# Feed-forward scores from two float32r parts in 48 rows, even and odd heads on separate halves of the array

**Trace summary.** How to read it: one execution, slowest core, us unless ns; L and a number is a source line. 1 busy time by engine, 2 the same in 40 slices (tenths; PEclk the granted TensorE clock), 3 DMA queues, 4 the chain that set the end, 5 groups by cost and what they waited for, 6 DMA issues and landing times.

```text
span 3172.3 us, 71028 instructions
## 1 busy us (share of the span) xinstructions
PE 2903.2 (92%) x20799; PEld 1430.3 (45%) x20799; DVE 2417.1 (76%) x4401; ACT 2090.6 (66%) x4155; POOL 1538.9 (49%) x1714
## 2 busy tenths in 40 slices
PE   6759999999999999999666599999999999999993
PEld 4533444444444444443455334444444444444432
DVE  4558888888888888886476688888888888888852
ACT  2316777777777777776566367777777777777771
POOL 2134555555555555552576545555555555555515
PEclk9969999999999999999766699999999999999996
DMA  3134555555555555552011345555555555555522
GB/s 104 47 102 110 125 124 124 124 124 124 124 124 124 124 124 124 123 123 70 16 39 34 105 109 126 124 124 123 123 123 123 124 124 124 124 124 122 123 72 71
DMA packets 257430, 344.99 MB, mean 109 GB/s; under 512 B 63642, under 2 KB 208558, under 8 KB 238894
## 3 DMA queue, kind: packets, MB, share of 16 engines
q1 hardware_dynamic: 257326, 343.62, 45.0%
HBM read 220.25 MB, written 87.30 MB: 97 GB/s over the span
## 4 chain that ended last, share of the span: by engine, by line
PE 82%; POOL 5%; issue 4%; DVE 4%; ACT 2%; DMA 1%; SPq 1%; POOLq 0%; ACTq 0%; DVEq 0%
PE bank L1052 22%; PE bank L1071 22%; PE bank L1078 21%; PE bank L994 3%; PE bank L1014 3%; PE bank L1003 3%; PE bank L1028 3%; PE bank L1025 2%; DVE negm L1491 1%; POOL rstd L675 1%; ACT pt L1292 1%; POOL nodes L807 1%; PE bank L978 0%; SPq L456 0%; DVE arena L1528 0%
## 5 line engine op out<-in xcount | busy, mean ns | idle before, releaser
L1491 DVE TENSOR_REDUCE negm<-bank 128x1 f32<-128x512 f32 x3072 | 1906.7, 683 | 439.4 <-PE bank L1071 438.1
L1292 ACT ACTIVATE pt<-bank 128x512 f32<-128x512 f32 x3072 | 1667.7, 594 | 635.4 <-PE bank L1078 594.9
L1071 PE MATMUL bank<-arena 96*128 96x512 bf16 x3072 | 1180.6, 385 | 31.3 <-DVE negm L1491 26.6
L1078 PE MATMUL bank<-arena 99*128 99x512 bf16 x3072 | 1170.5, 382 | 11.0 <-ACT pt L1292 7.2
L1052 PE MATMUL bank<-pt,va 128*32 128x512 f32 x6144 | 768.2, 604 | 0.0
L745 POOL TENSOR_TENSOR qparts<-qh,unit 128x512 bf16<-128x512 f32 x96 | 99.9, 1041 | 985.9 <-ACT qh L1301 985.9
L1078 PEld LDWEIGHTS bank<-arena 99*128 99x128 bf16 x3072 | 297.7, 97 | 499.3 <-ACT pt L1292 378.4
L1071 PEld LDWEIGHTS bank<-arena 96*128 96x128 bf16 x3072 | 300.0, 98 | 471.1 <-issue 309.6
L1052 PEld LDWEIGHTS bank<-pt,va 128*32 128x32 f32 x6144 | 158.1, 109 | 291.7 <-issue 290.0
L758 POOL TENSOR_TENSOR o_low<-o_low,rcp_rows 128x512 f32<-128x512 f32 x96 | 122.8, 1279 | 97.7 <-DMA rcp_rows<-reciprocals_between 97.7
L994 PE MATMUL bank<-nodes,wqk 128*128 (+2 forms) x576 | 140.7, 329 | 16.3 <-DMA wqk<-projections 16.3
(11 more groups left out here) (169 smaller groups left out, 2799.9 us busy)
## 6 DMA issues: line engine op xcount, KB each, us to landing
arena<-parts_between SPq DMA_DIRECT2D x192, 384.0 KB, 5.6
arena<-parts_between SPq DMA_DIRECT2D x192, 256.0 KB, 5.9
parts_between<-qparts SPq DMA_DIRECT2D x96, 384.0 KB, 8.1
parts_between<-kparts SPq DMA_DIRECT2D x96, 384.0 KB, 2.5
xv<-nodes SPq DMA_DIRECT2D x102, 256.0 KB, 2.4
arena<-parts_between SPq DMA_DIRECT2D x192, 128.0 KB, 6.7
rcp_rows<-reciprocals_between SPq DMA_DIRECT2D x768, 32.0 KB, 1.8
wqk<-projections SPq DMA_DIRECT2D x96, 129.0 KB, 2.1
```

What stands on the lines that cost most here:

```text
L1071: mm(s_ring[((r * H + h) * C + c) % S_BANKS][:, :], stack_q[r][0:ROWS, h, c * P:(c + 1) * P], stack_k[r][0:ROWS, h, :], start=True, stop=T ...
L1078: mm(t_ring[c % T_BANKS][:, :], stack_k[tr_][0:ROWS + PARTS, th, c * P:(c + 1) * P], stack_q[tr_][0:ROWS + PARTS, th, :], start=True, stop ...
L1292: nc.scalar.activation(pt[:, keep(c, tr_, th), :], t_ring[c % T_BANKS][:, :], ACT.Exp, scale=float(DH) ** -0.5).then_inc(exp_done, 1)
L1491: nc.vector.tensor_reduce(out=negm[:, r, c, h:h + 1], in_=s_ring[((r * H + h) * C + c) % S_BANKS][:, :], op=ALU.max, axis=AX.X, negate=Tru ...
```

**Starting point.**

| | before |
|---|---|
| median of 3 runs | 3172.01 us (3166.7 to 3172.71) |
| the profiled execution: its time, its span | 3174.11 us, 3172.3 us |
| PE (TensorE) busy | 2903.2 us, 92% |
| DVE (VectorE) busy | 2417.1 us, 76% |
| ACT (ScalarE) busy | 2090.6 us, 66% |
| POOL (GpSimd) busy | 1538.9 us, 49% |
| busy from 300 to 1300 us of the span (1000 us) | PE 1000.00, DVE 829.14, ACT 739.25, POOL 511.09 us |
| DMA | 344.99 MB, packets busy 45% of 16 engines' span |
| granted clock of TensorE, mean | 0.945 |

**Computes.**

```python
def _mha(q, k, v, wq, wk, wv, wo):
    B, S, d = q.shape
    dh = d // H                                     # H = 8, dh = 16
    qh = (q @ wq).reshape(B, S, H, dh)
    ...
    scores = jnp.einsum('bqhd,bkhd->bhqk', qh, kh) / jnp.sqrt(jnp.asarray(dh, q.dtype))
    attn = jax.nn.softmax(scores, axis=-1)
    ctx = jnp.einsum('bhqk,bkhd->bqhd', attn, vh).reshape(B, S, d)
    return ctx @ wo
for c in range(NUM_NOD):
    ...
    q = ew[c, 0] * (nodes[in_q] @ We[eq] + be[eq])
    k = ew[c, 1] * (nodes[in_k] @ We[ek] + be[ek])
    v = ew[c, 2] * (nodes[in_v] @ We[ev] + be[ev])
    o = _mha(q, k, v, Wq[c], Wk[c], Wv[c], Wo[c])
    nodes[c] = act_w[c] * o + q
```

**Patch.** The two parts are now float32r: the first is the value rounded to that type, the second the rest. Three products of parts (first by first, first by second, second by first) stand in 48 rows of 4-byte values, and the maximum adds 2 rows. Even heads lie in partitions 0 to 63 and odd heads in partitions 64 to 127, so that each score matmul uses one half of the rows of the array. The rows of ones are loaded by DMA instead of set by VectorE.

```diff
-PARTS = 3
-ROWS = 6 * DH
-Q_PARTS = (0, 1, 0, 1, 2, 0)
-K_PARTS = (0, 1, 2, 0, 0, 1)
+PARTS = 2
+ROWS = 3 * DH
+SIDE = P // 2
+Q_PARTS = (0, 0, 1)
+K_PARTS = (0, 1, 0)
...
-    pd = nc.dram_tensor("parts_between", [RING, 2, PARTS, D, S], BF16, kind="Internal").ap()
+    pd = nc.dram_tensor("parts_between", [RING, 2, PARTS, D, S], F32, kind="Internal").ap()
...
+        stacks = sb("stacks", [P, 2 * RING, H // 2, S])
+        stack_one = sb("stack_one", [H // 2 * C, P], F32R)
...
-        qparts, kparts = sb("qparts", [P, PARTS, S], BF16), sb("kparts", [P, PARTS, S], BF16)
+        qparts, kparts = sb("qparts", [P, PARTS, S], F32R), sb("kparts", [P, PARTS, S], F32R)
...
-        mrest = sb("mrest", [P, C, H])
-        mparts = sb("mparts", [P, C, PARTS, H], BF16)
-        mrow = sb("mrow", [PARTS * H, S], BF16)
+        mparts = sb("mparts", [P, C, PARTS, H], F32R)
+        mrow = sb("mrow", [PARTS * H, S], F32R)
...
-        STACK_LOADS = len(part_runs(Q_PARTS)) + len(part_runs(K_PARTS))
+        STACK_LOADS = 2 * (len(part_runs(Q_PARTS)) + len(part_runs(K_PARTS)))
+
+        def of_head(stack, h, rows, lo=0, hi=S):
+
+            return stack[h % 2 * SIDE:h % 2 * SIDE + rows, h // 2, lo:hi].bitcast(F32R)
...
                     for j in range(PARTS):
-                        sp.dma_start(stack_q[r][ROWS + j:ROWS + j + 1, :, :], mrow[j * H:(j + 1) * H, :]).then_inc(m_in, 16)
+                        for side in range(2):
+                            row = side * SIDE + ROWS + j
+                            sp.dma_start(stack_q[r][row:row + 1, :, :], mrow[j * H + side:(j + 1) * H:2, :].bitcast(F32)).then_inc(m_in, 16)
...
+                    if isinstance(u, int) and u < RING:
+                        for row in (ROWS, ROWS + 1, SIDE + ROWS, SIDE + ROWS + 1):
+                            sp.dma_start(stack_k[r][row:row + 1, :, :].rearrange("p a (b c) -> p (a b) c", c=P),
+                                         stack_one[:, :].bitcast(F32)).then_inc(stack_ones, 16)
                     for i, stack, order in ((0, stack_q[r], Q_PARTS), (1, stack_k[r], K_PARTS)):
                         for at_part, part, n in part_runs(order):
-                            sp.dma_start(stack[at_part * DH:(at_part + n) * DH, :, :],
-                                         pd[r, i, part:part + n].rearrange("t (e h) s -> (t e) h s", h=H)).then_inc(stack_in, 16)
+                            for side in range(2):
+                                row = side * SIDE + at_part * DH
+                                sp.dma_start(stack[row:row + n * DH, :, :],
+                                             pd[r, i, part:part + n].rearrange("t (e a g) s -> g (t e) a s", a=H // 2, g=2)[side]).then_inc(stack_in, 16)
...
                         nc.gpsimd.tensor_tensor(mparts[:, :, 0, :], m, unit_m, ALU.mult).then_inc(pool_own, 1)
                         pool.wait_ge(pool_own, n + 1)
-                        nc.gpsimd.tensor_tensor(mrest[:, :, :], m, mparts[:, :, 0, :], ALU.subtract).then_inc(pool_own, 1)
-                        pool.wait_ge(pool_own, n + 2)
-                        nc.gpsimd.tensor_tensor(mparts[:, :, 1, :], mrest[:, :, :], unit_m, ALU.mult).then_inc(pool_own, 1)
-                        pool.wait_ge(pool_own, n + 3)
-                        nc.gpsimd.tensor_tensor(mparts[:, :, 2, :], mrest[:, :, :], mparts[:, :, 1, :],
+                        nc.gpsimd.tensor_tensor(mparts[:, :, 1, :], m, mparts[:, :, 0, :].bitcast(F32),
                                                 ALU.subtract).then_inc(m_split, 1)
...
                         nc.gpsimd.tensor_tensor(parts[:, 0, :], src, unit_s, ALU.mult).then_inc(pool_own, 1)
-                        pool.wait_ge(pool_own, n + 3 * i + 1)
-                        nc.gpsimd.tensor_tensor(src, src, parts[:, 0, :], ALU.subtract).then_inc(pool_own, 1)
-                        pool.wait_ge(pool_own, n + 3 * i + 2)
-                        nc.gpsimd.tensor_tensor(parts[:, 1, :], src, unit_s, ALU.mult).then_inc(pool_own, 1)
-                        pool.wait_ge(pool_own, n + 3 * i + 3)
-                        nc.gpsimd.tensor_tensor(parts[:, 2, :], src, parts[:, 1, :], ALU.subtract).then_inc(done, 1)
+                        pool.wait_ge(pool_own, n + i + 1)
+                        nc.gpsimd.tensor_tensor(parts[:, 1, :], src, parts[:, 0, :].bitcast(F32), ALU.subtract).then_inc(done, 1)
...
-                        last = mm(t_ring[0][0:PARTS * H, c * P:(c + 1) * P], mparts[:, c, :, :].rearrange("p t h -> p (t h)"), identb[:, :],
+                        last = mm(t_ring[0][0:PARTS * H, c * P:(c + 1) * P], mparts[:, c, :, :].rearrange("p t h -> p (t h)"), identr[:, :],
                                   start=True, stop=True)
...
-                                mm(s_ring[((r * H + h) * C + c) % S_BANKS][:, :], stack_q[r][0:ROWS, h, c * P:(c + 1) * P],
-                                   stack_k[r][0:ROWS, h, :], start=True, stop=True).then_inc(s_full, 1)
+                                mm(s_ring[((r * H + h) * C + c) % S_BANKS][:, :], of_head(stack_q[r], h, ROWS, c * P, (c + 1) * P),
+                                   of_head(stack_k[r], h, ROWS), start=True, stop=True).then_inc(s_full, 1)
...
-                                mm(t_ring[c % T_BANKS][:, :], stack_k[tr_][0:ROWS + PARTS, th, c * P:(c + 1) * P],
-                                   stack_q[tr_][0:ROWS + PARTS, th, :], start=True, stop=True).then_inc(t_full, 1)
+                                mm(t_ring[c % T_BANKS][:, :], of_head(stack_k[tr_], th, ROWS + PARTS, c * P, (c + 1) * P),
+                                   of_head(stack_q[tr_], th, ROWS + PARTS), start=True, stop=True).then_inc(t_full, 1)
...
-                    i = {-AHEAD: 0, 0: 1, 1: 2}.get(v)
-                    if i is not None:
-                        dve.wait_ge(k_split, UNITS * f + 1)
-                        if f:
-                            dve.wait_ge(w_full, 2 * B)
-                        else:
-                            dve.wait_ge(x_st, 16 * B)
-                            dve.wait_ge(xt_out, 2 * B)
-                            dve.wait_ge(node_st, 16 * B)
-                        if f and i:
-                            dve.wait_ge(wo_full, 2 * B)
-                        nc.vector.memset(stack_k[i][ROWS:ROWS + PARTS, :, :], 1.0).then_inc(stack_ones, 1)
```

More of the change, by code:

```diff
@@ L11 @@
 I32 = mybir.dt.int32
+F32R = mybir.dt.float32r
 P = 128
@@ L73, in hybrid_kernel @@
         nodes = sb("nodes", [P, SLOTS, B, S])
-        arena = sb("arena", [P, 2 * RING * H * S], BF16)
+        with nc.sbuf_tensor("arena", [P, RING * H * S], F32) as arena:
+            pass
+        stacks = sb("stacks", [P, 2 * RING, H // 2, S])
+        stack_one = sb("stack_one", [H // 2 * C, P], F32R)
         pt = sb("pt", [P, sum(PT_RING), S])
@@ L91, in hybrid_kernel @@
         ident = sb("ident", [P, P])
-        identb = sb("identb", [P, P], BF16)
+        identr = sb("identr", [P, P], F32R)
         ones = sb("ones", [P, P])
@@ L108, in hybrid_kernel @@
         rstd = sb("rstd", [P, 3, C])
-        stack_q = [arena[:, (2 * i) * H * S:(2 * i + 1) * H * S].rearrange("p (h s) -> p h s", h=H) for i in range(RING)]
-        stack_k = [arena[:, (2 * i + 1) * H * S:(2 * i + 2) * H * S].rearrange("p (h s) -> p h s", h=H) for i in range(RING)]
-        af = arena[:, :].bitcast(F32)
+        stack_q = [stacks[:, 2 * i, :, :] for i in range(RING)]
+        stack_k = [stacks[:, 2 * i + 1, :, :] for i in range(RING)]
+        af = arena
         at = [0]
@@ L516, in store_parts @@
                     sp.wait_ge(split, UNITS * f + u + 1)
-                    sp.dma_start(pd[r, i].rearrange("t d s -> d t s"), parts[:, :, :]).then_inc(stored, 16)
+                    sp.dma_start(pd[r, i].rearrange("t d s -> d t s"), parts[:, :, :].bitcast(F32)).then_inc(stored, 16)
                 def load_stacks(u, r):
@@ L667, in _ @@
                 pattern=[[-1, P]], channel_multiplier=1))
-            nc.gpsimd.tensor_copy(identb[:, :], ident[:, :]).then_inc(ident_done, 1)
+            nc.gpsimd.tensor_copy(stack_one[:, :], ones[0:H // 2 * C, :])
+            nc.gpsimd.tensor_copy(identr[:, :], ident[:, :]).then_inc(ident_done, 1)
             nc.gpsimd.memset(va[:, :, :, :, DH:VW], 1.0).then_inc(consts, 1)
@@ L716, in count @@
                     if stage == "m":
-                        return 6 * capped(v, AHEAD) + 3 * (v - 1) + base
-                    return 6 * (v + AHEAD) + 3 * capped(v, 0) + base
+                        return 2 * capped(v, AHEAD) + (v - 1) + base
+                    return 2 * (v + AHEAD) + capped(v, 0) + base
                 def step(v, r):
@@ L770, in ffn_run @@
                 run(pool, step, between)
-                pool_count[0] = base + 9 * UNITS
+                pool_count[0] = base + 3 * UNITS
             over = lambda t: t[:, :].unsqueeze(1).to_broadcast([P, C, D])
@@ L1063, in step @@
                         if live(tu) and th == 0:
```

(6 more changed lines are left out.)

**Effect.** The kernel now needs 3.3% more time.

The kernel became slower: 3276.11 us, median of 4 runs (3267.57 to 3284.14), against 3171.68 us, a ratio of 1.033 with a 95% interval of 1.030 to 1.036.

The account below looks back on a forecast made before the run. VectorE was to replace TensorE as the limit: 22.1 us plus 1.7 of starving gives 23.7 us per unit instead of 26.7. Saving 288 us in 96 units, plus a few at the ends, gave 2880 us, between 2790 and 3040.

Parts of the forecast that it names:

- 288 us were forecast: Whole loop of feed-forward units: 3.0 us saved per unit in 96 units, 288 us in all.
- That TensorE bounds the loop, at 26.7 us per unit: Feed-forward loop before the change: TensorE is the limit, at 26.7 us per unit, 2567 us in 96 units.
- That the scores on the two halves overlap: Score matmuls: a second score and the first one it meets use different halves of the array and overlap.
- That a float32r column streams as fast as a bf16 one: Score matmuls: float32r was taken to stream at bf16's rate per column, an assumption that no profile row showed.
- That a pair of scores therefore takes 0.25 us and TensorE needs 20.5 us per unit: Score pairs in the loop: about 0.25 us instead of 0.44, so TensorE needs about 20.5 us per unit, below VectorE.
- the 12.7 us of the rest: TensorE's time per unit outside the 32 score pairs: values, projections and the node, 12.7 us.
- That VectorE would become the limit and starve 1.7 us per unit: Loop after the change: VectorE limits, starving 1.7 us in value bursts and at row maxima, giving 23.7 us per unit.
- the 22.1 us that the prediction gave to VectorE's own work: VectorE's need per unit in the loop, reductions and other operations together, by busy shares: 22.1 us.
- The rival way, float32r at a quarter of the rate, 4430 us: Score pairs take 0.85 us instead of 0.44, 13 us more per unit, about 4430 us; any slower outcome had chance 0.11.

**Why the prediction was wrong.**

The main cause of the slower kernel is float32r: the same kernel with its parts in bf16, on the same halves and in the same order, took 3080.78 us, and the one in float32r 3276.11 us. That is 195 us. The kernel before, in bf16 at whole height, took 3171.68 us, and float32r at whole height 3314.87 us. So the halves gain 91 us in bf16 and 39 us in float32r, and float32r costs 143 us at whole height and 195 us on the halves. (The kernel before also has a third part and longer splits on GpSimd; beside each of these runs it took between 3172 and 3174 us.) That the halves gained so little, where 288 us were forecast, goes mainly to the changes between matmuls of half and of whole height, about 3.5 us per unit; the waits of second scores for ScalarE take part of the rest.

The change of type also halved the bytes of the stack loads, but TensorE waited for stack loads at most 11.5 us in all in the kernel after, so they explain no more than that.

A unit issues 64 score matmuls in 16 stretches of four; between two stretches stands a visit to something else, 12 times a piece of a projection or of the node and 4 times a burst of value matmuls. Each row is the time from the first start of a stretch, piece or burst to the start of what follows, from TensorE's starts between 330 and 1330 us, in us per unit (sums differ from the last row by rounding):

| | before | after: float32r, halves | bf16, halves | float32r, whole height |
|---|---|---|---|---|
| 16 stretches of four scores | 14.4 | 12.7 | 11.0 | 17.2 |
| 12 pieces | 4.4 | 6.7 | 6.8 | 3.2 |
| 4 value bursts | 7.6 | 7.9 | 7.6 | 7.9 |
| a unit | 26.5 | 27.3 | 25.4 | 28.3 |

- **That TensorE bounds the loop, at 26.7 us per unit: right.** With each second score of the kernel before cut to half its stream, 3.5 us less on TensorE per unit, it took 2991.4 us, 6% less. TensorE was not the only bound: of 3.5 us spared only 2.0 came back.
- **That the scores on the two halves overlap: right.** The two scores of a pair start together, at 1204.69 in the trace of the kernel after. With all heads read from one half of the rows, so that no two scores could overlap, the second started 0.33 us after the first (1062.63 and 1062.96, at a granted clock of 0.96).
- **That a float32r column streams as fast as a bf16 one: right, within 0.02 us per matmul.** At whole height float32r scores were 0.23 to 0.24 us apart, bf16 ones 0.22.
- **That a pair of scores therefore takes 0.25 us and TensorE needs 20.5 us per unit: this is the step that failed.** TensorE took 27.3 us per unit and was busy in 999 of 1000 us of the loop. (32 times 0.25 us and the 12.7 us of the rest are 20.7; that is no part of the miss.) The sum took every pair for one in a long run of pairs and left everything else as it was, but only two pairs stand between two visits. Two terms are missing in it, the two points marked so below.
- **Missing: what float32r costs behind a visit, 1.9 us per unit.** The second pair behind a visit came 0.33 us after the first in float32r and 0.22 us after it in bf16; 16 times 0.11 us is 1.8 us, and the stretches of scores took 12.7 us against 11.0. The other 0.3 us lies in the one burst that also transposes the row maxima, 2.33 us against 2.06. The 0.11 us goes with the weight load: in float32r its record is 0.18 us long and begins together with the first matmul, which then shows 0.50 us instead of 0.39, and in bf16 it is 0.09 us long, begins together with the first matmul too, and that shows 0.39. No run changed the load alone, so that it is the load, and not something else in the type, is read from the records and not shown by an experiment. The Trainium skill says in "TensorE: Matmul & The Clock Gate", section "Weight-path perf modes — Fast Weight Load (FWL) and DoubleRow", that the fast load is on for 128 weights of a type other than FP32. The traces agree if float32r counts as FP32 there: the load of 128 columns took 183 ns in it and 94 ns in bf16.
- **At whole height float32r costs about the same, 1.8 us, but not by the same sum:** there the first score behind a piece starts 0.11 us sooner and the second 0.13 us later, so the 12 pieces lose only 0.2 us; 0.8 us is the slower stream in 48 matmuls, 0.5 us the second score behind each of 4 bursts, and 0.3 us the row maxima.
- **Missing: the change of height, about 3.5 us per unit.** Value bursts use tiles of 32 columns, projections the whole array, scores now half of its rows. A piece began 0.32 us behind the last score, and the next score 0.49 us behind the start of the piece, where it was 0.22 and 0.30: 0.29 us for each of 12 pieces, in float32r and in bf16 alike. In the table, 2.3 or 2.4 us of it stand in the row of the pieces, and the rest in the stretches ahead of them. With the pieces cut to 64 rows, so that the array stayed at half height, a piece began 0.24 us behind the last score, and the next score was done 0.70 us after the piece began, instead of 1.00. The Trainium skill says in "TensorEngine Tiling (Array Packing)", section "Key Properties", that changing the tiling mode drains TensorE, and changing the tile does not. By that rule the traces agree: 0.32 us with the change of height and 0.24 us without it. These 3.5 us are half of the 7 us that the overlap of 32 pairs spares.
- **That VectorE would become the limit and starve 1.7 us per unit: too small.** The page of before has 438.1 us of waiting for first scores, or 4.6 us per unit, nearly all of it in the value bursts, and the change doesn't touch the bursts. In the halves in bf16, 327.9 us of it were left, 3.4 us per unit, and with the 22.1 us that the prediction gave to VectorE's own work they make 25.5, near the 25.4 us measured. So even without float32r VectorE waited twice as long as the prediction allowed.
- **The rival way, float32r at a quarter of the rate, 4430 us: wrong**, by the stream of 0.23 us. Neither of the two terms that came true was named.

The parts add up like this, per unit: the overlap spares 7.0 us, the changes of height take 3.5 of them, and 1.1 us of gain are left in bf16. The 2.4 us between lie in the stretches of scores: their second scores start late behind the first score of their pair, and the page of the bf16 halves gives 252.0 us, 2.6 us per unit, in which their loads stood idle until ScalarE had emptied a bank. That these waits are the 2.4 us is read from the trace, and no run took them or the gaps away at full clock. float32r then adds 1.9 us, which gives the 27.3 us measured, 0.8 more than before.

**What to carry to other kernels.**

Price a matmul with what it costs right behind other work and not with its stream alone, above all where the type changes from two bytes to four: here only two pairs of scores stood between two visits, and in float32r the second came 0.33 us behind the first, not 0.23. Packing matmuls into tiles of the array has a price at every change of tile size; count the changes per unit, at about 0.3 us for one visit here, against what the overlap spares. Drawing the visits together did not help in this kernel: it took 3647.62 us, and the kernel before took 3374.22 us with its own drawn together, since the second scores then waited for ScalarE. And read the idle time of the next engine in line first: where it already waits in a part that the change doesn't touch, that wait stays in the floor.

**What the runs showed of the hardware.**

Work at half height went with a lower granted clock in some stretches. In the first steps of a network only first scores and projections run. The window from 220 to 240 us, in the kernel before, then in the kernel after (length, busy us of PE, PEld, DVE, ACT and POOL, granted clock, DMA share, GB/s):

```profile
220.00:240.00 20.00, 12.50 (x42) 5.53 (x41) 18.91 (x27) 1.27 (x2) 6.47 (x9) 0.74 0.28 77
```

```profile
220.00:240.00 20.00, 19.66 (x42) 10.09 (x42) 15.34 (x26) 1.27 (x2) 2.79 (x4) 0.50 0.16 52
```

From 200 to 220 us the clock was 0.62 before and 0.50, which is 1.2 GHz, after, with TensorE busy in 15.29 and 16.87 of 20 us. All five kernels with scores at half height had 0.50 in both windows, in float32r and in bf16. Those with scores at whole height had 0.50 to 0.66 in the first window and 0.67 to 0.83 in the second: 0.66 and 0.83 with float32r, and the lowest, 0.50 and 0.67, with bf16 and the projection pieces drawn together. So the lower clock went with the height and not with the type, but the order of the work matters too. It may be a part of the 34 us that the profiled execution lost outside the loop; no run separates it. In the loop the kernel after kept 1.00 (300 to 1300 us). With all heads in one half of the rows the clock was 0.65 to 0.88 there, with the projections too at half height 0.96, and with the projection pieces drawn together 0.90, where the kernel before with its pieces drawn together kept 1.00. What sets it was not isolated.

A second score that waits for ScalarE pays for its load in float32r as well: in the kernel after the load of such a score started only when the wait was over, at 1206.39 us, and the matmul showed 0.50 us instead of 0.39. In the halves in bf16 a score that had waited in the same way, at 1206.30 us, showed 0.39 us.
